# Attention's squares and sums in its loop, constant matmuls in its pauses, routed ends on three engines, first statistics ahead of the constants

## The edit

Three parts of the kernel are changed.

- Prologue: VectorE takes the statistics of the first piece of `x` before it waits for the constants.
- Routed layer's end, in both routed layers: pieces 0 and 2 of the odd table are scaled and added by VectorE in one operation, piece 1 is scaled by ScalarE and added by GpSimd, piece 3 is scaled by ScalarE and added by VectorE. The block ends without GpSimd's drain.
- Gated attention: a tile's squares are taken by ScalarE at the end of its turn of the loop (one turn's buffer of two), and summed by VectorE a turn later; the output's reciprocal is split, 8 tiles first, 24 after the first two scaled groups. TensorE multiplies constants into an unused bank in four places: 12 at the start, 24 after the projections, 4 after the decays' last sum, 14 behind the loop.

The lists of semaphore names are left out.

```diff
@@ -350,6 +350,8 @@
             nc.vector.memset(m.ones_bf[:], 1.0).then_inc(derived, 1)
             nc.vector.memset(m.ones_row8[:], 1.0).then_inc(derived, 1)
             nc.vector.memset(m.filler_bf[:], 1.0).then_inc(derived, 1)
+            dve.wait_ge(loaded[0], 16)
+            statistics_of_piece(m, 0)
             dve.wait_ge(const_loaded, 16)
             nc.vector.tensor_copy(m.identity_bf[:], m.c("identity")).then_inc(derived, 1)
             nc.vector.tensor_copy(m.upper_bf[:], m.c("upper")).then_inc(derived, 1)
@@ -364,7 +366,7 @@
             nc.vector.tensor_scalar(m.own_tile_size_bf[:], m.c("chunk_of"), float(P), None, ALU.mult).then_inc(derived, 1)
             nc.vector.tensor_scalar(m.causal_band_bf[:], m.c("upper_band"), -1.0, -MASKED,
                                     ALU.add, ALU.mult).then_inc(derived, 1)
-            for n in range(PIECES):
+            for n in range(1, PIECES):
                 dve.wait_ge(loaded[n], 16)
                 statistics_of_piece(m, n)
     m.own = [const_loaded, derived, *loaded]
@@ -454,13 +456,15 @@
 
         PAIRS_EARLY = 4
         PAIRS_BESIDE = {n: range(PAIRS_EARLY * (n + 1), PAIRS_EARLY * (n + 2)) for n in range(3)}
+        ON_VECTOR, ON_POOL, SCALED_LAST = (0, 2), 1, 3
         UNITS_BESIDE = {3 + n: ((2 * n, 2 * n + 1) if n < 3 else (n + 3,)) for n in range(STEPS0 - 3)}
 
         def piece(n):
 
             return slice(PIECE * n, PIECE * n + PIECE)
 
-        with nc.Block() as block:
+        x_added, = s.sems("x_added")
+        with nc.Block(no_gpsimd_drain=True) as block:
 
             @block.sync
             def _(sp):
@@ -623,12 +627,22 @@
                                                               ALU.mult, ALU.add)
                     last.then_inc(x_updated, 1)
                 dve.wait_ge(x_updated, ONE + UNITS + PIECES)
-                for n in range(PIECES):
-                    dve.wait_ge(odd_scaled, ONE + n + 1)
-                    nc.vector.tensor_tensor(m.x[:, piece(n), :], odd_sums[:, piece(n), :], m.x[:, piece(n), :],
-                                            ALU.add).then_inc(x_updated, 1)
-                    dve.wait_ge(x_updated, ONE + UNITS + PIECES + n + 1)
+
+                for k, n in enumerate(ON_VECTOR):
+                    dve.wait_ge(reloaded_odd[n], ONE + 16)
+                    for t in range(PIECE * n, PIECE * n + PIECE):
+                        last = nc.vector.scalar_tensor_tensor(m.x[:, t, :], odd_sums[:, t, :], factor[:, t:t + 1],
+                                                              m.x[:, t, :], ALU.mult, ALU.add)
+                    last.then_inc(x_updated, 1)
+                    dve.wait_ge(x_updated, ONE + UNITS + PIECES + k + 1)
                     statistics_of_piece(m, n)
+                dve.wait_ge(x_added, ONE + 1)
+                statistics_of_piece(m, ON_POOL)
+                dve.wait_ge(odd_scaled, ONE + 2)
+                nc.vector.tensor_tensor(m.x[:, piece(SCALED_LAST), :], odd_sums[:, piece(SCALED_LAST), :],
+                                        m.x[:, piece(SCALED_LAST), :], ALU.add).then_inc(x_updated, 1)
+                dve.wait_ge(x_updated, ONE + UNITS + PIECES + len(ON_VECTOR) + 1)
+                statistics_of_piece(m, SCALED_LAST)
 
             @block.scalar
             def _(act):
@@ -681,7 +695,7 @@
                 for n in range(STEPS0):
                     step(n)
                 act.wait_ge(factors_ready, ONE + 1)
-                for n in range(PIECES):
+                for n in (ON_POOL, SCALED_LAST):
                     act.wait_ge(reloaded_odd[n], ONE + 16)
                     for t in range(PIECE * n, PIECE * n + PIECE):
                         last = nc.scalar.activation(odd_sums[:, t, :], odd_sums[:, t, :], ACT.Copy, scale=factor[:, t:t + 1])
@@ -898,6 +912,10 @@
                                                 ).then_inc(added[expert % 2], 16)
                 for both in added:
                     pool.wait_ge(both, 16 * E0 // 2 * HALVES)
+                pool.wait_ge(x_updated, ONE + UNITS + PIECES)
+                pool.wait_ge(odd_scaled, ONE + 1)
+                nc.gpsimd.tensor_tensor(m.x[:, piece(ON_POOL), :], odd_sums[:, piece(ON_POOL), :],
+                                        m.x[:, piece(ON_POOL), :], ALU.add).then_inc(x_added, 1)
 
 
 def gated_attention(m, name):
@@ -936,7 +954,8 @@
         state = s.sbuf("state", [P, 2, CHUNKS, CHUNK])
         o_ss, o_root = (s.sbuf(n, [P, TILES, HEADS]) for n in ("o_ss", "o_root"))
         o_n, o_t = (s.sbuf(n, [P, 2, BANK]) for n in ("o_n", "o_t"))
-        o_squares = s.sbuf("o_squares", [P, TILES, H])
+
+        o_squares, o_sums = s.sbuf("o_squares", [P, 2, H]), s.sbuf("o_sums", [P, TILES + 1, HEADS])
 
         (loaded, xn_ready, xt_summed, xt_ready, proj_summed, squared, gate_summed, z_ready,
          mid_vector, mid_scalar, cumulated, totalled) = s.sems(
@@ -947,14 +966,15 @@
          scores_summed, probs_ready, state_step, pv_ready, carried, cross_ready, o_summed, o_ready) = s.sems(
             "qkv_ready decayed_ready left_taken qkt_summed qkt_ready heads_ready gates_ready decay_summed decay_ready "
             "scores_summed probs_ready state_step pv_ready carried cross_ready o_summed o_ready")
-        (o_gated, o_squared, o_ss_ready, o_rooted, o_scale, on_ready, ot_summed, ot_ready, out_summed, x_updated) = s.sems(
-            "o_gated o_squared o_ss_ready o_rooted o_scale on_ready ot_summed ot_ready out_summed x_updated")
+        (squares_cleared, o_gated, o_squared, o_ss_ready, o_rooted, o_scale, on_ready, ot_summed, ot_ready, out_summed, x_updated) = s.sems(
+            "squares_cleared o_gated o_squared o_ss_ready o_rooted o_scale on_ready ot_summed ot_ready out_summed x_updated")
 
         xt_banks, gate_banks = [m.banks[:, 6 * n, :] for n in range(2)], [m.banks[:, n, :] for n in (5, 7)]
         proj_banks = [m.banks[:, 1 + u, :] for u in range(GROUP)]
         since_bank, to_end_bank = m.banks[:, 0, :], m.banks[:, 1, :]
         totals_bank, spread_bank = m.banks[:, 2, 0:P], m.banks[:, 3, 0:P]
 
+        filler_bank = m.banks[:, 4, :]
         left_banks, cross_banks = m.banks[:, 0:4, 0:CHUNK], m.banks[:, 0:4, CHUNK:2 * CHUNK]
         score_banks, pv_banks = m.banks[:, 0:4, P:2 * P], m.banks[:, 0:4, 2 * P:3 * P]
         decay_banks, qkt_bank, o_bank = [m.banks[:, 4 + n, :] for n in range(2)], m.banks[:, 6, 0:3 * P], m.banks[:, 7, 0:H]
@@ -1124,6 +1144,13 @@
                                             decay[:, u % 2].rearrange("p (r n) i -> p r (n i)", r=BANDS),
                                             ALU.mult).then_inc(probs_ready, 1)
 
+                def summed(t, u):
+
+
+                    nc.vector.tensor_reduce(o_sums[:, bass.ds(t, 1), :].rearrange("p n h -> p (n h)"),
+                                            o_squares[:, u, :].rearrange("p (h d) -> p h d", d=HD), AX,
+                                            ALU.add).then_inc(o_ss_ready, 1)
+
                 def turn(t, b, u):
                     if exists(t + 1, TILES):
                         carried_on(t + 1, 2 * b + (u + 1) // 2, (u + 1) % 2)
@@ -1133,7 +1160,11 @@
                     dve.wait_ge(cross_ready, ONE + t + 1)
                     dve.wait_ge(o_summed, ONE + t + 1)
                     nc.vector.tensor_tensor(qkvg[:, t, 0:H], o_bank, o_cross[:], ALU.add).then_inc(o_ready, 1)
-
+                    dve.wait_ge(o_squared, ONE + t)
+                    summed(t, (u + 1) % 2)
+
+                nc.vector.memset(o_squares[:, 1, :], 0.0).then_inc(squares_cleared, 1)
+                dve.wait_ge(squares_cleared, ONE + 1)
                 for t in range(3):
                     normed(t, t)
                 nc.vector.memset(state[:, 0, 0, :], 0.0)
@@ -1143,15 +1174,13 @@
                 turns(dve, turn, TILES, RING)
 
 
-                for n in range(2):
-                    dve.wait_ge(o_squared, ONE + n + 1)
-                    nc.vector.tensor_reduce(o_ss[:, HALF * n:HALF * n + HALF, :].rearrange("p n h -> p (n h)"),
-                                            o_squares[:, HALF * n:HALF * n + HALF, :].rearrange("p n (h d) -> p (n h) d", d=HD), AX,
-                                            ALU.add).then_inc(o_ss_ready, 1)
-                dve.wait_ge(o_ss_ready, ONE + 2)
-                nc.vector.tensor_scalar(o_ss[:], o_ss[:], 1.0 / HD, RMS_EPS, ALU.mult, ALU.add).then_inc(o_scale, 1)
+                dve.wait_ge(o_squared, ONE + TILES)
+                summed(TILES, (TILES + 1) % 2)
+                dve.wait_ge(o_ss_ready, ONE + TILES + 1)
+                nc.vector.tensor_scalar(o_ss[:], o_sums[:, 1:, :], 1.0 / HD, RMS_EPS, ALU.mult, ALU.add).then_inc(o_scale, 1)
                 dve.wait_ge(o_rooted, ONE + 1)
-                nc.vector.reciprocal(o_ss[:], o_root[:]).then_inc(o_scale, 1)
+
+                nc.vector.reciprocal(o_ss[:, 0:2 * GROUP, :], o_root[:, 0:2 * GROUP, :]).then_inc(o_scale, 1)
                 dve.wait_ge(o_scale, ONE + 2)
```

(27 more changed lines are left out.)

## What the kernel has to compute

```python
x = x + 0.5 * _L0_ffn_ref(_layernorm(x), ...)     # routed, stage 1
x = x + _L0_attn_ref(_layernorm(x), ...)          # gated attention, stage 2
x = x + 0.5 * _L0_ffn_ref(_layernorm(x), ...)     # routed, stage 3
...
def _L0_attn_ref(x, Wq, Wk, Wv, Wg, Wgt, Wo):     # 16 heads of 8
    q = rmsnorm(x @ Wq); k = rmsnorm(x @ Wk); v = rmsnorm(x @ Wv)
    g = x @ Wg
    gt = jax.nn.log_sigmoid(x @ Wgt) / GATE_NORM
    ...
    o, _ = chunk_gate_retention(qr, kr, vr, gtr, CHUNK)
    o = rmsnorm(o)                                # over the 8 elements of a head
    o = o.transpose(0, 2, 1, 3).reshape(b, t, dim)
    o = jax.nn.silu(g) * o
    return o @ Wo
...
def _L0_ffn_ref(...):
    ...
    routed = jax.ops.segment_sum(yp, tok, num_segments=T).reshape(b, s, H)
    return routed + shared
```

## Where the time went without the edit

| | us |
|---|---|
| median of three runs | 1148.01 |
| profiled execution, its own time | 1143.55 |
| its span | 1141.8 |

### One profiled run, no edit

How to read it: one execution, slowest core, us unless ns; L and a number is a source line. 1 busy time by engine, 2 the same in 40 slices (tenths; PEclk the granted TensorE clock), 3 DMA queues, 4 the chain that set the end, 5 groups by cost and what they waited for, 6 DMA issues and landing times. The chain is left out here.

```text
span 1141.8 us, 25087 instructions
## 1 busy us (share of the span) xinstructions
PE 803.4 (70%) x8912; PEld 621.0 (54%) x8912; DVE 574.6 (50%) x1909; ACT 369.9 (32%) x955; POOL 604.3 (53%) x594
## 2 busy tenths in 40 slices
PE   4566766631968999947556766633898838989896
PEld 2445655531536666635435644522687736768785
DVE  7543422128635666658543432128455535665552
ACT  2311211104863333332211211104255524325553
POOL 0378888870025666600478888860277730006775
PEclk9756986765979999969756897666999978998999
DMA  9923333356200000003623733356322240052222
GB/s 307 242 52 49 46 46 46 47 76 181 82 0 3 0 0 0 1 1 119 172 52 48 211 49 45 46 88 164 102 66 78 73 104 8 0 148 73 72 76 54
DMA packets 105653, 86.41 MB, mean 76 GB/s; under 512 B 9410, under 2 KB 96708, under 8 KB 104932
## 3 DMA queue, kind: packets, MB, share of 16 engines
q0 software_dynamic: 30816, 34.24, 16.0%
q1 hardware_dynamic: 74756, 51.15, 15.8%
HBM read 48.98 MB, written 36.37 MB: 75 GB/s over the span
## 5 line engine op out<-in xcount | busy, mean ns | idle before, releaser
L896 POOL DMA_INDIRECT sum<-s_y,s_index x128 | 204.1, 1594 | 39.0 <-issue 36.3
L1532 POOL DMA_INDIRECT s_got<-normed,s_source x78 | 77.1, 988 | 174.4 <-DVE s_target L1625 151.2
L875 POOL DMA_INDIRECT s_got<-dispatch,s_index x128 | 127.2, 994 | 52.9 <-issue 38.1
L592 DVE TENSOR_TENSOR s_y<-banks,s_weight 128x512 f32<-128x512 f32 x32 | 22.1, 692 | 154.0 <-POOLq L893 133.7
L1698 ACT ACTIVATE s_h_t<-banks,s_current 128x128 f32<-128x128 f32 x312 | 88.8, 373 | 5.8 <-PE banks L1806 5.5
L1820 PE MATMUL banks<-experts,s_h_t 128*128 x624 | 83.3, 276 | 2.8 <-DVE s_y L1651 2.8
L1806 PE MATMUL banks<-s_xs_t,s_current 128*128 128x128 f32 x624 | 85.0, 281 | 0.0
L1806 PEld LDWEIGHTS banks<-s_xs_t,s_current 128*128 128x128 f32 x624 | 81.7, 202 | 0.2
L1820 PEld LDWEIGHTS banks<-experts,s_h_t 128*128 128x128 f32 x624 | 75.8, 192 | 3.6 <-issue 3.5
L786 PE MATMUL banks<-s_gate_up,s_got_t 128*128 128x128 f32 x256 | 58.5, 400 | 22.0 <-ACT s_got_t L666 22.0
L997 POOL TENSOR_TENSOR s_gates<-s_z,const 128x512 f32<-128x512 f32 x32 | 33.5, 1048 | 76.3 <-DVE s_z L1072 76.3
(11 more groups left out here) (284 smaller groups left out, 1894.8 us busy)
## 6 DMA issues: line engine op xcount, KB each, us to landing
sum<-zeros SPq DMA_DIRECT2D x4, 2048.0 KB, 11.6
dispatch<-s_rows SPq DMA_DIRECT2D x8, 640.0 KB, 12.1
s_gate_up<-in_L_ffn_gate_up SPq DMA_DIRECT2D x2, 2048.0 KB, 11.2
s_down<-in_L_ffn_down SPq DMA_DIRECT2D x4, 1024.0 KB, 17.1
s_rows<-sum SPq DMA_DIRECT2D x8, 512.0 KB, 5.9
s_xn_t<-sum SPq DMA_DIRECT2D x8, 512.0 KB, 6.5
normed<-x_all SPq DMA_DIRECT2D x8, 512.0 KB, 5.4
normed<-s_xn SPq DMA_DIRECT2D x8, 512.0 KB, 6.8
```

The source lines that it names most:

```text
L875: pool.indirect_dma_start(got[:, step % RING, n % GROUP, :], None, dispatch, bass.IndirectOffsetOnAxis(ap=index[:, n:n + 1], axis=0)).then ...
L896: pool.indirect_dma_start(sums[expert % 2], bass.IndirectOffsetOnAxis(ap=index[:, c:c + 1], axis=0), y[:, step % 2, c % GROUP, :], None, c ...
L1532: pool.indirect_dma_start(got[:, n % XRING, :], None, normed, bass.IndirectOffsetOnAxis(ap=source[:, n:n + 1], axis=0)).then_inc(gathered[ ...
```

## Timing with the edit

| | before | after |
|---|---|---|
| median, us | 1146.98 (4 runs, 1142.51 to 1148.97) | 1131.24 (4 runs, 1128.36 to 1131.56) |
| profiled execution: its own time / its span, us | 1143.55 / 1141.8 | 1131.47 / 1129.7 |

What follows compares the result with a forecast made beforehand. Stages run one after another behind barriers, so what a stage loses at its ends is lost outright. Terms 7.5 - 1 + 5.5 + 1.5 + 1.5 = 15 us less gave 1133 us, between 1126 and 1141 us.

Steps and rivals of the forecast that it cites:

- The tail: Attention, last output sum to first scaled group: about 11 us of serial squares, sums and reciprocal; moving and splitting takes 7.5 us off.
- The charge of 1 us for the rest of the reciprocal: Attention's tail: the reciprocal's other 2.5 us falls mostly into VectorE's pauses; 1 us charged, paid back by constant matmuls.
- The loop: Attention's loop: a reduction of about 0.25 us and square of about 0.28 us fit idle time; 1 us loss allowed.
- The way to the slower side that was named: Attention's loop: square and reduction delay copies and left product, 0.25 us each, 32 turns, 20 us; about 1153 us; slower 0.03.
- Attention's start and middle: TensorE starts cold there; at full clock the middle gives about 3.5 us, the start 2 us, less some filler overrun.
- The routed ends: Routed layers' ends: VectorE no longer waits 2.00 and 1.04 us for ScalarE, pieces cost 2.1 instead of 1.2; 1.5 us off.
- The prologue: Before the first layer: 5.05 us of idleness can take one piece's statistics, 1.5 us off.

## Afterwards

### Why the prediction was right, and where it was not

The forecast was 1133 us, 15 us less; measured were 1131.24 us, and 14.3 us less by the ratio. The main cause of the gain is attention, 253.67 us before and 238.59 us after in the profiles, and in it two chains, where each operation waits for the one before and the engines have nothing else to do: the output's norm behind the loop (7.87 us less, from squares and sums moved into the loop and a split reciprocal), and the decays and masks ahead of the loop, which go through TensorE and ran at 0.57 of its full clock until constant matmuls were put ahead of them (5.70 us less, with attention's start). Most of the forecast's mechanism held; the routed ends and the prologue did not come out as forecast.

- **The tail (forecast 7.5 us less; measured 7.87 us).** Between the last output sum and the first scaled group stood squares of 3.71 us, sums of 4.48 us and a reciprocal of 3.35 us, 11.35 us with waits and overlap; 3.59 us are left. The forecast's own pieces (about 11 us, less 0.5, 1.28 and 0.9 us that stay) give 8.3 us and not the 7.5 us that it stated; what stays is 3.59 us and not 2.7 us, for the scaling of the sums (0.43 us) and the root (0.63 us) stand there too, while only 0.52 us of the table load are exposed. The stated 7.5 us are near the measured 7.87 us partly by that. With the squares and sums in the loop and the reciprocal split, and nothing else, the tail took 27.17 us instead of 35.07 us and the kernel 0.9925 of its time (0.9899 to 0.9952).
- **The charge of 1 us for the rest of the reciprocal, paid back by the constants behind the loop.** The net was right and the reason was not. The 14 constants, with the other groups of constants but without the other parts of the change, took 0.08 us off the tail, and without them the shortened tail was as short as with them (27.17 and 27.20 us), though the granted clock from the first scaled group on was 0.91 and not 1.00. So they paid nothing back; the rest of the reciprocal (2.55 us) ran while TensorE and ScalarE made the first transposes, copies and products.
- **The loop (1 us of loss allowed; measured 0.15 us of 152 us).** A reduction of 0.28 us and a square of 0.31 us went into idle time: VectorE's wait for TensorE shrank from 0.74 us to 0.55 us. The whole loop took between 150.5 and 153.4 us in seven traces, with and without the new work, so a loss of 1 us would not be seen in it. But from the second to the 29th output sum, 27 turns, it took 126.07 us before and 126.06 us after, so the turns lost nothing. The way to the slower side that was named, both additions on the loop's ring for 20 us, is excluded.
- **Attention's start and middle (forecast 5.5 us less; measured 7.36 us up to the first state product, 5.70 us at the second output sum).** The mechanism held: start and projections gave 2.6 us and the middle 4.8 us, where 2 and 3.5 us were forecast. But 1.66 us of that were given back in the loop's first two turns, which no term foresaw: there the granted clock was 0.50 of the full one from 340.3 to 347.0 us, and the masks of the third tile ran at the lower level again (1.91 us for two, not 1.02 us); that this is the whole cause is not shown. So 5.70 us reached the loop's steady turns, and that is close to the forecast. The middle is a chain that goes through TensorE several times, and its clock was 0.57 of the full one there before and 1.00 after: the four matmuls on the decays went from 3.75 to 1.98 us, the eight behind them from 1.71 to 0.95 us, the two mask matmuls of the first two tiles from 1.92 and 1.83 us to 1.02 us each. The constants alone made the kernel 0.9941 of its time (0.9913 to 0.9969). The Trainium skill, in "TensorE: Matmul & The Clock Gate", Part 1 (the HAM clock gate), has the throttled clock as the default that activity releases; these traces agree (0.57 without the constants, 1.00 with them).
- **The routed ends (forecast 1.5 us less; measured 1.4 us more in the profiles).** This step failed. The wait for ScalarE did go, 1.04 and 2.00 us. What was left out is that VectorE's scaling and adding of a piece and GpSimd's addition of another do not run at the same time. Eight operations took 2.19 us alone and 3.62 us beside GpSimd's; with that addition moved to VectorE they took 2.18 us. The hold is 1.44 us in each of the two ends; an estimate from these rows, 1.4 us more less 2.9 us of hold, is 1.5 us less without it, so this one omission accounts for the whole miss. With the new ends alone the kernel took 1.0011 of its time (0.9997 to 1.0025). The traces of before had the sign: in attention's loop VectorE's operation on 32 state columns takes 0.25 us, and 0.79 us when GpSimd is at its 1.04 us one.
- **The prologue (forecast 1.5 us less; not seen in the time).** The first layer started 0.80 us earlier after the change, and 1.43 us earlier with this part alone, so one piece's statistics of 1.64 us do fit into the wait for the constants. In the time nothing was seen: ratio 1.001 (0.9996 to 1.0024) alone. In the kernel after, the first gather went out at 48.51 us, against 48.56 us before, so the lead was gone by then; with this part alone it went out at 46.65 us, and the lead was lost later. Why is open.

The sum is nearer than its parts, and that is luck. The ends came out 2.9 us worse than forecast and the prologue gave nothing that the time shows; against that stand the 1 us charged to the loop and not spent, and 1.50 us in the loop's last three turns (13.04 us before, 11.54 us after), where the granted clock had fallen to 0.50 in the kernel before. That last gain is hardly the change's: with the routed ends alone, and attention unchanged, these turns took 11.35 us, with the constants alone 13.92 us. The profiled spans differ by 12.1 us and not 14.3 us: the rest of the kernel moved by a few microseconds without a changed instruction. The first routed layer, from its start to its last addition into DRAM, took 1.37 us more in the profile after, and the first one-expert layer's loop, from its first gather to its last scatter, between 107.4 and 110.7 us over all traces.

### What to carry to other kernels

Work that stands whole between a loop and what follows it costs its full length, and the same work spread over the turns can be free where the engine waits for another one in every turn: look for the wait, not for the busy share. Constant matmuls are worth something where a chain goes through TensorE right behind them and they end before their successor's data come (here 0.10 us before); look how long the clock stays up behind them, for part of the gain can be given back (here 1.66 of 7.36 us). They are worth nothing where other engines work past their end, or where another engine sets the pace: the output's part took 23.6 us at a clock of 0.91 and of 1.00. Before work is spread over VectorE and GpSimd, look up how many SBUF tensors each operation reads, and whether a short operation of that form is already slow beside GpSimd.

### What the runs showed of the hardware

In these runs VectorE's operation on two tensors in SBUF waits until GpSimd's operation on two tensors in SBUF ends; it is not slowed a little, it stands. In the first routed end of the kernel after, the first of VectorE's eight operations takes 1.78 us where a free one takes 0.35 us, and ends 0.15 us behind GpSimd's addition. The rows of the kernel before, in attention's loop:

```profile
403.56 1.04 POOL L1011 TENSOR_TENSOR s_q_heads<-s_qk_t,const 128x512 f32<-128x512 f32 x1
403.61 0.26 DVE L1112 TENSOR_TENSOR s_left_next<-banks,const 128x96 f32<-128x96 f32 x1 [0.74 <-PE banks L1336]
...
403.86 0.79 DVE L1096 SCALAR_TENSOR_TENSOR s_state<-s_state,s_chunk_decay,s_left 128x32 f32<-128x32 f32 x1
...
404.82 0.25 DVE L1096 SCALAR_TENSOR_TENSOR s_state<-s_state,s_chunk_decay,s_left_next 128x32 f32<-128x32 f32 x1 [0.17 <-DVE s_state L1096]
```

GpSimd's operation ends at 404.60, VectorE's at 404.65, though it is one of 0.25 us. From 352 to 480 us of that trace, 43 of these operations take more than 0.3 us, and each ends 0.05 us behind an operation of GpSimd. The operation of 0.26 us, which reads one tensor from PSUM and one from SBUF, is not held by the same GpSimd operation. Nor are the statistics, which read one tensor: eight take 1.64 us, the last 0.79 us of it beside GpSimd's addition, and 1.64 us without it. The Trainium skill says the same in "SBUF — State Buffer", "Who interferes with whom": VectorE with two SBUF inputs contends with a GpSimd instruction that reads SBUF, and with at most one input, outside the 2-port modes, it does not. The measured 3.62, 3.45 and 4.15 us, by how late VectorE came, and 2.18 us without GpSimd agree.
